# Attention passes: products of weights and values two quads at a time, and the second pass behind the first maxima

### What does this kernel compute?

```python
x = x + _L0_attn_ref(_layernorm(x, axis=-1), ...)             # 16 heads of 8, one shared K and V
x = x + _L0_xattn_ref(_layernorm(x, axis=-1), ctx_1024, ctx_1024, ...)   # cross attention, with biases
x = x + _L0_ffn_ref(_layernorm(x, axis=-1), ...)              # top 2 of 8 experts
x = x + _L1_attn_ref(_layernorm(x, axis=-1), ...)             # attention across the batch, and a convolution
x = x + _L1_xattn_ref(_layernorm(x, axis=-1), ctx_1024, ...)  # cross attention with a relative bias
x = x + _L1_ffn_ref(x, ...)                                   # one of 8 experts
```

```python
logits = jnp.einsum('bhqd,bhkd->bhqk', q, k) * SCALE          # + (q - k) * w_rel[h] in the last one
attn = jax.nn.softmax(logits, axis=-1)
out = jnp.einsum('bhqk,bhkd->bhqd', attn, v)
```

### Which lines change?

The step list: both products of a pair of quads stand at the same head of a tick (behind head 7 and behind head 15), with four buffers of exponentials in place of two. The list before the first tick holds pass 0 alone; pass 1's projection steps go behind heads 0, 1 and 2 of the first tick. Around this: pass 0's cut is divided between VectorE and GpSimd; the stacks are cleared on ScalarE, and their constant rows filled on GpSimd earlier, as float32 words that hold two bfloat16 ones; the bias copy `bvw` on ScalarE comes behind pass 0's values; and the rows of the relative bias are made and loaded in "across" in place of "relative".

```diff
+PROBS = 4
 TICK = (
 ...
-    (2, "pv", -2, 2),
 ...
     (7, "ot", -2, 1),
+    (7, "pv", -2, 2),
     (7, "pv", -2, 3),
 ...
-    (12, "pv", -1, 0),
 ...
+    (15, "pv", -1, 0),
     (15, "pv", -1, 1),
 ...
+FIRST_TICK = (
+    (0, "norm"),
+    (0, "xnt"),
+    (0, "read_xnt"),
+    (1, "qk"),
+    (1, "read_qk"),
+    (2, "v"),
+    (2, "read_v"),
+)
 def attention_steps(n):
 ...
     add("stat", 0)
-    for v in range(2):
-        for kind in ("norm", "xnt", "read_xnt", "qk", "read_qk", "v", "read_v"):
-            add(kind, v)
-            if v == 0 and kind == "read_qk":
-                add("stat", 1)
-        if v == 0:
-            add("load", 0)
-    add("weights_in", 0)
+    for kind in ("norm", "xnt", "read_xnt", "qk", "read_qk"):
+        add(kind, 0)
+    add("stat", 1)
+    for kind in ("v", "read_v", "load", "weights_in"):
+        add(kind, 0)
     for t in range(n + 2):
         for h in range(H):
 ...
             add("max", t, h)
+            if t == 0:
+                for at, kind in FIRST_TICK:
+                    if at == h:
+                        add(kind, 1)
 ...
-        prob = [sb(f"prob{i}", [P, QUAD, HALVES, S], F32) for i in range(2)]
+        prob = [sb(f"prob{i}", [P, QUAD, HALVES, S], F32) for i in range(PROBS)]
 ...
 # attention_phase, SyncE: the relative rows leave (they stand in across_phase now, word for word)
-                sp.wait_ge(s_rel, 9)
-                for qk, at, src in ((0, 0, relrow[:, 0:3, :]), (1, 3, relrow[:, 0:3, :]),
-                                    (0, 3, relrow[:, 4:5, :].to_broadcast([H, 3, S])),
-                                    (1, 0, relrow[:, 3:4, :].to_broadcast([H, 3, S]))):
-                    sp.dma_start(rel_scratch[qk, at:at + 3].rearrange("c h q -> h c q"), src).then_inc(s_rel_w, 16)
-                sp.wait_ge(s_rel_w, 16 * 5)
-                for i in range(STACKS):
-                    for qk, dst in ((0, stackQ[i]), (1, stackK[i])):
-                        sp.dma_start(dst[ROW_REL:ROW_REL + 6, :, :], rel_scratch[qk]).then_inc(s_relrows, 16)
 ...
 # GpSimd
+            def fill_ones(i):
+                rows = stackK[i][ROW_M:ROWS_ALL, :, :].rearrange("p h q -> p (h q)").bitcast(F32)
+                pool.memset(rows, ONES_BF16).then_inc(s_kones, 1)
+                pool.wait_ge(s_kones, i + 1)
 ...
                 elif kind == "read_qk":
-                    cut(pool, v)
+                    if v == 0:
+                        pool.wait_ge(s_qk, 1)
+                        pool.tensor_tensor(r32[:, :, :], qk32_[0][:, :, :], parts_[0][:, 0, :, :], ALU.subtract).then_inc(s_part, 1)
+                        if first_load:
+                            pool.wait_ge(s_part, 2)
+                            for i in range(1, STACKS):
+                                fill_ones(i)
+                    else:
+                        cut(pool, v)
 ...
-                    if first_load and 1 <= v <= STACKS:
-                        pool.wait_ge(s_parts, v + 1)
-                        pool.memset(stackK[v - 1][ROW_M:ROWS_ALL, :, :], 1.0).then_inc(s_kones, 1)
-                        pool.wait_ge(s_kones, v)
 ...
 # ScalarE
+            def clear(t):
+                act.activation(t[0:ROW_M, :, :].rearrange("p h q -> p (h q)").bitcast(F32),
+                               ident[0:ROW_M, 0:1].to_broadcast([ROW_M, H * S // 2]), ACT.Copy, scale=0.0).then_inc(s_zeros, 1)
+            if first_load:
+                act.wait_ge(s_ident, 2)
+                clear(stackQ[0])
+                clear(stackK[0])
 ...
 # read_xnt of pass 0 (the same four lines stand behind read_v of pass 0 now, with the other clears behind them)
-                    if v == 0:
-                        for i in biased:
-                            act.wait_ge(s_w, 16 * n_w)
 ...
-                            act.activation(W[i]["bvw"][:, :], ident[:, :], ACT.Identity, bias=W[i]["bv"][:, 0:1], scale=0.0)\
-                                .then_inc(s_bvw, 1)
 ...
-                    if k % QUAD == 0 and q >= 2:
-                        act.wait_ge(s_pv, q - 1)
-                    act.activation(prob[q % 2][:, m % QUAD, :, :].rearrange("p b c -> p (b c)"),
+                    if k % QUAD == 0 and q >= PROBS:
+                        act.wait_ge(s_pv, q - PROBS + 1)
+                    act.activation(prob[q % PROBS][:, m % QUAD, :, :].rearrange("p b c -> p (b c)"),
 ...
 # VectorE (its own clear(i) of the stacks and rel_rows() leave this phase)
+                elif kind == "read_qk" and v == 0:
+                    dve.wait_ge(s_qk, 1)
+                    dve.tensor_tensor(parts_[0][:, 1, :, :], qk32_[0][:, :, :], parts_[0][:, 0, :, :], ALU.subtract).then_inc(s_part, 1)
+                    dve.wait_ge(s_part, 2)
+                    dve.tensor_tensor(parts_[0][:, 2, :, :], r32[:, :, :], parts_[0][:, 1, :, :], ALU.subtract).then_inc(s_parts, 1)
 ...
 # across_phase, VectorE: rel_rows(), nine small operations each waiting for the one before, behind the norms
             dve.wait_ge(s_w, 128)
+            rel_rows()
```

More of the change, by code:

```diff
@@ L119 @@
     (15, "ot", -1, 0),
+)
+ONES_BF16 = 1.0019378662109375
+FIRST_TICK = (
[6 more added lines that the diff above has]
+    (2, "read_v"),
 )
@@ L213, in attention_phase @@
         biased = [i for i, lay in enumerate(layers) if lay.get("bq") is not None]
[L214 to L221, removed]
         s_x_in = [sem("s_x_in0"), sem("s_x_in1")]
@@ L233, in attention_phase @@
         s_bo = sem("s_bo")
-        s_rel = sem("s_rel")
-        s_rel_w = sem("s_rel_w")
-        s_relrows = sem("s_relrows")
         s_bn = sem("s_bn")
@@ L314, in _ @@
                 sp.dma_start(x_all[:, HALVES:TILES, :], x_dram[:, HALVES:TILES, :]).then_inc(s_x_in[1], 16)
-            if rel is not None:
-                sp.dma_start(wr[:, :], rel).then_inc(s_rel_w, 16)
             for lay, w in zip(layers, W):
@@ L367, in _ @@
                         sp.wait_ge(made, count)
+                        if part == 1 and v == 0:
+                            sp.wait_ge(s_part, 2)
                         for qk, (first, step, times) in enumerate(PART_SLOTS[part]):
@@ L390, in cut @@
             eng.wait_ge(s_qk, v + 1)
-            if v >= 1:
-                eng.wait_ge(s_parts, v)
+            eng.wait_ge(s_parts, v)
             if v >= 2:
@@ L407, in _ @@
                                    base=0, pattern=[[-1, P]], channel_multiplier=1).then_inc(s_ident, 1)
-            if rel is not None:
-                pool.iota(pos[:, :], [[1, S]], base=0, channel_multiplier=0,
-                          allow_small_or_imprecise_dtypes=True).then_inc(s_rel, 1)
             pool.memset(one[:, :], 1.0).then_inc(s_one, 1)
@@ L432, in _ @@
                     if v == 0 and first_load:
+                        pool.wait_ge(s_norm, 1)
                         for t in Vp:
                             pool.memset(t[:, :, :], 1.0).then_inc(s_vones, 1)
+                        pool.wait_ge(s_vones, VBUFS)
+                        fill_ones(0)
                 elif kind == "read_qk":
-                    cut(pool, v)
+                    if v == 0:
[7 more added lines that the diff above has]
+                        cut(pool, v)
                     if v // B in biased:
@@ L455, in _ @@
                     act.activation(xnT[v % 2][:, :], miscA[:, 0:S], ACT.Copy).then_inc(s_xnT, 1)
-                    if v == 0:
-                        for i in biased:
-                            act.wait_ge(s_w, 16 * n_w)
-                            if first_load:
-                                act.wait_ge(s_ident, 2)
-                            act.activation(W[i]["bvw"][:, :], ident[:, :], ACT.Identity, bias=W[i]["bv"][:, 0:1], scale=0.0)\
-                                .then_inc(s_bvw, 1)
                 elif kind == "read_qk":
@@ L490, in _ @@
                         ACT.Copy).then_inc(s_v, 1)
+                    if v == 0:
+                        for i in biased:
+                            act.wait_ge(s_w, 16 * n_w)
+                            act.activation(W[i]["bvw"][:, :], ident[:, :], ACT.Identity, bias=W[i]["bv"][:, 0:1], scale=0.0)\
+                                .then_inc(s_bvw, 1)
+                        if first_load:
+                            for i in range(1, STACKS):
+                                clear(stackQ[i])
+                                clear(stackK[i])
                 elif kind == "scores":
@@ L513, in _ @@
         def _(dve):
[L514 to L539, removed]
             for kind, v, k in STEPS:
@@ L554, in _ @@
                     ins.then_inc(s_stat, 1)
-                    if v == 1:
-                        clear(1)
                 elif kind == "norm":
@@ L566, in _ @@
                     ins.then_inc(s_norm, 1)
-                    if v == 0 and rel is not None:
-                        rel_rows()
                     if v == 1 and biased:
@@ L572, in _ @@
```

(54 more changed lines are left out.)

### What does the profiler show before the change?

One profiled execution on the slowest core, in us unless ns is written; L12 is line 12 of the kernel. 1 busy time (PEld: TensorE's weight loads), 2 busy tenths in 40 slices (PEclk: granted clock), 3 DMA queues, 4 the chain that ended last, 5 costly groups with the idle time before them and its releaser, 6 DMA issues. The chain is left out here.

```text
span 886.8 us, 16080 instructions
## 1 busy us (share of the span) xinstructions
PE 682.0 (77%) x5435; PEld 487.7 (55%) x5448; DVE 577.5 (65%) x1290; ACT 400.6 (45%) x852; POOL 429.8 (48%) x508
## 2 busy tenths in 40 slices
PE   1689999999999556999941856754999999348962
PEld 1346666666665356788841536752466665147751
DVE  5687888888886247354436679953778784345653
ACT  1147777777776411555520630001277777221530
POOL 5462435546440143777744369704363540353774
PEclk9999999999999857999985987885599999658997
DMA  5432434465450010211141000004754630010114
GB/s 167 109 91 77 116 89 114 104 131 129 96 116 3 2 47 1 55 52 53 53 113 39 1 0 1 1 10 98 173 144 102 146 79 2 16 36 10 51 55 119
DMA packets 73148, 62.05 MB, mean 70 GB/s; under 512 B 10058, under 2 KB 65034, under 8 KB 72906
## 3 DMA queue, kind: packets, MB, share of 16 engines
q1 hardware_dynamic: 69102, 52.90, 24.0%
q0 software_dynamic: 3968, 8.13, 3.1%
HBM read 34.39 MB, written 26.18 MB: 68 GB/s over the span
## 5 line engine op out<-in xcount | busy, mean ns | idle before, releaser
L580 DVE TENSOR_REDUCE self_cross_mx<-self_cross_maxP 128x2 f32<-128x512 f32 x256 | 166.8, 703 | 45.7 <-PE self_cross_maxP L664 44.9
L497 ACT ACTIVATE self_cross_prob<-self_cross_scoresP 128x512 f32<-128x512 f32 x256 | 139.3, 605 | 26.0 <-PE self_cross_scoresP L686 25.1
L664 PE MATMUL self_cross_maxP<-stackK,stackQ 96*128 96x256 bf16 x512 | 103.0, 286 | 3.4 <-DVE self_cross_mx L580 2.3
L580 DVE TENSOR_REDUCE relative_mx<-relative_maxP 128x2 f32<-128x512 f32 x128 | 82.9, 686 | 30.9 <-PE relative_maxP L664 30.3
L686 PE MATMUL self_cross_scoresP<-stackQ,stackK 98*128 98x256 bf16 x512 | 97.6, 275 | 2.9 <-DMA stackQ<-self_cross_mparts 2.8
L497 ACT ACTIVATE relative_prob<-relative_scoresP 128x512 f32<-128x512 f32 x128 | 69.7, 602 | 15.2 <-PE relative_scoresP L686 14.5
L395 POOL TENSOR_TENSOR self_cross_parts<-self_cross_qk,self_cross_parts 128x512 bf16<-128x512 f32 x16 | 18.5, 1157 | 117.6 <-ACT self_cross_parts L475 57.3
L1173 POOL DMA_INDIRECT result_rows<-ffn_y,ffn_put x62 | 61.0, 984 | 22.1 <-issue 15.5
L700 PE MATMUL self_cross_outP<-self_cross_prob,Vp 128*32 128x256 f32 x1024 | 68.5, 385 | 1.4 <-ACT self_cross_prob L497 1.2
L1408 DVE TENSOR_TENSOR ffn_hlo<-ffn_hTP,ffn_hhi 128x512 fp32r<-128x512 f32 (+1 forms) x62 | 36.5, 589 | 47.0 <-ACT ffn_hhi L1240 47.0
L686 PEld LDWEIGHTS self_cross_scoresP<-stackQ,stackK 98*128 98x128 bf16 x512 | 44.4, 98 | 34.9 <-ACT self_cross_prob L497 14.4
(11 more groups left out here) (343 smaller groups left out, 1661.3 us busy)
## 6 DMA issues: line engine op xcount, KB each, us to landing
stackQ<-part_scratch SPq DMA_DIRECT2D x48, 192.0 KB, 3.5
part_scratch<-self_cross_parts SPq DMA_DIRECT2D x32, 192.0 KB, 2.4
stackK<-part_scratch SPq DMA_DIRECT2D x32, 192.0 KB, 5.2
part_scratch<-self_cross_parts SPq DMA_DIRECT2D x32, 128.0 KB, 2.1
self_cross_raw<-experts SPq DMA_DIRECT2D x8, 512.0 KB, 3.7
ffn_late<-result_rows SPq DMA_DIRECT2D x12, 256.0 KB, 4.1
part_scratch<-relative_parts SPq DMA_DIRECT2D x16, 192.0 KB, 2.7
relative_raw<-experts SPq DMA_DIRECT2D x8, 384.0 KB, 3.1
```

Of the source, the lines that this page charges most:

```text
L497: act.activation(prob[q % 2][:, m % QUAD, :, :].rearrange("p b c -> p (b c)"), scoresP[m % SBANKS][:, :, :].rearrange("p b c -> p (b c)"), ...
L580: dve.tensor_reduce(mx[v % 2][:, :, k:k + 1], maxP[m % 2][:, :, :], AX.X, ALU.max).then_inc(s_max, 1)
L664: ins = pe.matmul(maxP[m % 2][:, c, :], stackQ[v % STACKS][0:ROWS_MAX, k, c * P:(c + 1) * P], stackK[v % STACKS][0:ROWS_MAX, head_of(v, k) ...
```

### What were the times without the change?

| What | Before |
| --- | --- |
| Median of three runs | 888.98 us |
| The profiled execution: its own time, its span | 888.56 us, 886.8 us |
| TensorE matmul, weight load: busy over the span | 682.0 us, 487.7 us |
| VectorE, ScalarE, GpSimd: busy over the span | 577.5 us, 400.6 us, 429.8 us |
| 60 to 365 us (most of self_cross): TensorE matmul, VectorE, ScalarE busy of 305 us | 272.44, 220.33, 186.77 us |
| The same stretch: granted TensorE clock | 0.93 |
| 600 to 640 us (start of relative): TensorE matmul, VectorE busy of 40 us | 25.72, 22.60 us |
| The same stretch: granted TensorE clock | 0.50 |
| 480 to 560 us (most of across): VectorE busy of 80 us | 62.84 us |

### What was predicted before the run?

The prediction took TensorE to bind the steady part and a serial chain to delay self_cross's first maxima. Its terms, 10 + 7 + 8 - 2 = 23 us off 889, gave 866 us, range 850 to 879 us.

### Did it help?

The edit cost 2.2% of the run time.

The changed kernel takes 908.63 us (median of four runs, 905.91 to 910.68) against 889.25 us for the kernel before beside it: a ratio of 1.0221, with a 95% interval of 1.0185 to 1.0257. It is 2.2% slower. The profiled execution has a span of 906.4 us, where the kernel before has 886.8 us.

The account below looks back on a forecast made before the run.

Parts of the forecast that it names:

- The steady part: Steady passes, where TensorE is busy 272.44 of 305 us: pairing products gains 8 us, a little over a quarter of 30.
- The saving itself: Each of 48 pairs of products pays 0.62 us around its weight loads once instead of twice, at most 30 us.
- The other side that was named: Blocks of two quads starve VectorE's maxima, some 34 us lost against 15 gained at the starts: near 908 us; slower 0.04.
- The start of self_cross: Start of self_cross: first maximum near 20 us instead of 28.91, with pass 1's load on the path; 10 us gained.
- The start of relative: Start of relative: bias-row transfers no longer stand ahead of pass 0's spill; 7 us gained.
- The bias rows made in across: In across: nine small operations for the bias rows go onto VectorE, busy 62.84 of 80 us there; 2 us lost.

Follow-up runs that it names:

- shorter maxima: The changed kernel, pairs kept, with each row maximum taken over the first 128 of 256 keys: 875.71 us, 0.9859 of the kernel before.

### Why was the prediction wrong?

The forecast was 866 us, with 0.90 for faster; measured were 908.63 us, 2.2% slower. The main cause: the products of weights and values that stood behind heads 2 and 12 of a pass had given TensorE something to do while VectorE was at other work than maxima. Moved into pairs, they left TensorE standing near those places for a buffer of maxima. With the four products put back at their old places and all else of the change kept, the kernel takes 881.02 us, so the pairs cost 27 us; TensorE's idle time ahead of the maxima, between 60 and 280 us, is 0.9 us with the products put back and 14.4 us with the pairs.

- The steady part, forecast at 8 us gained because TensorE binds there, is the step that failed: the pairs lost 27 us. Before, TensorE was busy 15.56 us of a pass of 15.75 us, but that was a property of the order: VectorE, with 13.1 us of work a pass, kept up because the products stood where it fell behind. The forecast did allow for VectorE holding TensorE up, by cutting 30 us to 8, but no row stood behind that cut; it looked at VectorE's share of the time and not at what VectorE does behind heads 0 to 2 (it splits the turned maxima and makes a normalization) and behind head 10 (a division and, in eight passes of self_cross, statistics of a later pass). At these places TensorE, at 0.44 us a head for scores and maxima, meets VectorE, at 0.62 to 0.69 us a maximum and its other work, with two buffers between them. In a steady pass with statistics of the changed kernel the wait behind head 10 adds 1.15 us (a start 1.37 us behind the group ahead, in place of 0.22), the wait behind head 2 adds 0.56 us, and the next step, which turns the normalized tokens, 0.28 us; less 0.46 us saved by two pairs that is 1.53 of the 1.65 us that a pass grew.
- The saving itself, still weight loads paid once a pair in place of twice, was sized too high at 0.62 us. The still time was paid once, but the weight loads of a pair took 1.45 us, not twice 0.59. A pair saved 0.23 us, 11 us over 48 pairs, where the forecast put 30 us as the most.
- The other side that was named, 0.7 us lost in each of 48 pairs because a block twice as long starves VectorE of maxima, with 15 us gained at the two starts, gave 908 us, which is the time that came. That is in part luck: the pairs cost 27 us and not 34, and the rest of the change gained 7 and not 15. VectorE does idle longer beside the pairs (1.77 and 2.45 us in a pass, where it idled 0.91 and 1.59), but the block's length is not the reason. With one head's maxima put between the two products the kernel took 907.94 us, no less. With pairs and blocks kept and only VectorE's statistics moved from behind head 10 to beside the pair, it took 899.98 us, and a pass fell from 17.40 to 16.74 us. What costs is that the two engines' work other than scores and maxima no longer falls together.
- The start of self_cross, forecast at 10 us gained. The first maximum came 7.7 us sooner, but the first pass's maxima were all turned only 5.6 us sooner, since the second pass's projection now stands between them. The mechanism was right; the size was little more than half of what was put.
- The start of relative, forecast at 7 us gained. The first maximum came 5.9 us sooner after the phase's begin; at the turned maxima 0.8 us were left. The sixteen maxima with the second pass's projection between them took 19.5 us; before, without it among them, they took 14.4 us. The way to the first maximum got shorter by nearly what was put, and the second pass behind the first maxima gave it back.
- The bias rows made in across, forecast at 2 us lost: from its first operation to the first of relative, across took 118.1 us before and 118.8 us after, and 120.5 us in the kernel with the products put back. So the loss was 0.7 to 2.4 us, about as forecast.

The starts, right or half right, made the change without its pairs 0.8% faster than the kernel before (0.9918, 0.9891 to 0.9944). The trace of the kernel before held the answer: in one pass, the products of 1.0 us at 160.24 and 169.65 us stand beside VectorE's work that is not maxima (159.41 to 161.36 us, with one maximum among it, and 169.05 to 170.30 us).

The Trainium skill, Perfetto Trace Analysis, section Optimization Strategy, says that where the most contended engine changes over time, interleaving the regimes may help. This case agrees from the other side: undoing such an interleaving cost 27 us. The same section of the Trainium skill says that the same gap repeating on the engine that should be saturated can mean too few buffers. The 0.99 us gap behind head 10 repeats in each steady pass with statistics and is a wait for one of two buffers of maxima; a third buffer was not tried, so no run here shows whether it would close the gap.

### What carries over to other kernels?

An engine that shows 99% busy in a pass may be so because its filler stands where its partner falls behind; before moving work that "only" changes places, lay the rows of both engines over one pass and see what the work covers. Grouping work saved 0.23 us a pair here and lost more at the places that it left. Moving the partner's other work to where the group stands made up a part: the statistics were worth 0.66 us a pass, and the kernel stayed slower than with the products spread (899.98 against 881.02 us). A projection put between the first results of a pipeline brings the first one sooner and the last one later: count to the last.

### What was not expected of the hardware?

Two products of 16 matrix instructions on quarters of the array, put back to back, load weights for 1.45 us, where each alone loads for 0.59 us: the second sixteen add 0.86 us. That is just what the second product adds to TensorE's time (1.86 us in place of 1.00), so the 0.41 us of still loads behind a single product were no measure of what a pair could save. What holds the second loads back, no run here shows.

In the profiled execution of the changed kernel TensorE's granted clock fell to its lower level (1.2 GHz, 0.50) inside self_cross for 6.8 us, from 218.20 us on, while TensorE stood 1.23 us for the turned maxima to land. The window of that stretch (columns as above) and the row:

```profile
218.20:225.00 6.80, 6.14 (x40) 3.50 (x44) 2.02 (x5) 2.77 (x6) 0.85 (x1) 0.50 0.61 116
```

```profile
218.86 0.61 PE L666 MATMUL self_cross_scoresP<-stackQ,stackK 98*128 98x256 bf16 x2 [1.23 <-DMA stackQ<-self_cross_mparts]
```

That pass took 21.07 us in place of 17.40; one with such a wait of 1.16 us at the full clock took 18.03 us, so the lower clock cost some 3 us. In each of the three other kernels with grouped products (one head between them, shorter maxima, statistics moved) the clock fell for 3.4 us (with the statistics moved, twice) within 1.3 us of the end of such a wait, of 1.22 to 1.79 us; in the three with spread products, where these waits stayed under 0.9 us in the steady passes, it did not fall between 56 and 284 us. A wait of 1.57 us in the changed kernel passed without a fall, so the length of the wait alone does not decide it, and no run here separates what sets it off.
